# First graph of a four-layer graph network: adjacency loaded only in its transposed form, row sums taken by TensorE, and the product with theta held in PSUM until the norms are known

## The chip, the cores and the metric

One Trainium2 chip, all 8 cores. Each core works on two of the sixteen graphs, alone and with the same program. The metric is the device time of the slowest core in microseconds, lower is better.

## The reference

x is (16, 1024, 256) and adj (16, 1024, 1024) of zeros and ones, both float32. Four layers follow one another, each with a residual and a layer norm:

```python
def gated(x, adj, theta, W_h, W_t, b_t):          # layers 0 and 2
    norm = ((adj.sum(-1) + 1e-6) ** -0.5)[..., None]      # layer 0: of |adj|
    f_hom = (adj @ ((x @ theta) * norm)) * norm
    f_het = x @ W_h
    gate = sigmoid(x @ W_t + b_t)
    return elu(gate * f_hom + (1 - gate) * f_het)
def chain(h, adj, W, conv_w, conv_b):             # layer 1
    a = adj / (adj.sum(2) + 1e-9)
    curr = out = h @ W.T                          # out = conv_w[0] * curr
    ...                                           # three times curr = a @ curr, out += conv_w[k] * curr
    return leaky_relu(out + conv_b)
def last(x, adj, weight, bias):                   # layer 3
    return adj @ (x @ weight) + bias
x = layernorm(x + layer(x))                       # after each
```

## The kernel before

A graph is cut into T = 8 tiles of 128 rows. Each core runs eight steps, ORDER = (layer 0, slot 0), (layer 0, slot 1), (layer 1, slot 0) and so on; slot is which of its two graphs. Step.place is the step's number; place 0 is the step that the change is about, and place 1 is layer 0 of the second graph.

A step of a gated layer goes: x is turned by TensorE (`turn`, `turned`), four pairs of tiles. It is kept as a high part of 32 bits rounded to TensorE's fp32r format and a low part, the remainder (`xt_hi`, `xt_lo`), as are the weights (`w_hi`, `w_lo`). So a product of x with a 256-column weight is six matmuls for a tile (two halves of the 256 features, three pairs of parts). `through_weights` does one tile: theta and W_h side by side (512 columns, L462), then W_t for the logits (256 columns, L476). ScalarE copies the W_h half to `side` (L703) and writes the high part of theta's product times the norm (`high_part`, L677), VectorE adds the bias (`logits`, L825) and writes the low part (`remainder`, L832). Then `product` multiplies the adjacency by high and low parts: eight output tiles t, each a sum over eight blocks m (L524). The first three output tiles are begun together, block by block, the others one after the other; VectorE reads each finished one (`read_last`, L873 in a gated layer), and between them TensorE turns the next step's x.

The adjacency stays on the core for all layers, as `adj` in fp32r, transposed, since a block is TensorE's stationary operand. In layer 0 it comes through five staging buffers (`stage_adj`). The list PASSED sets the order of its loads, all issued by SyncE's queue: for each slot eight tiles of rows, then eight of the transposed matrix, 512 KB each. A buffer is loaded again when its readers are done (`stage_free`). Of a row tile, ScalarE takes the sums of absolute values (`degrees`, L583), and VectorE a mask that collects the sign bits and the low bits which fp32r would lose (`mask`, L778; the first one L784). A transposed tile is copied to `adj` (`copy_tile`, L767 on VectorE, L591 on ScalarE); COPIES and LOOKS say at which place in each engine's order. The collected bits are summed to one mark for each partition (`mark`, ScalarE L597), TensorE adds the marks up (`add_marks`, L427), VectorE makes a flag of it (`find_flag`, L791), and every engine that cares reads it: where it is set a slow, general path is taken, which these inputs do not take. `end_sums` (L632) then copies the sums for the other layers. GpSimd makes the norms (degree + 1e-6) ** -0.5 for two tiles at a time (`find_norms`, L999 and L1002) as soon as the degrees are there, and `high_part` waits for them.

Every engine has its own program in a fixed order and waits on semaphores. A wait holds all that stands behind it on its engine. Small and later loads (the second graph's x, the second layer's weight) are put between the adjacency loads by their number n.

Of the kernel before, what the change touches and what calls it, by code (L numbers as in the profile page):

```python
# [19 lines left out]
P = 128  # L20
# [20 lines left out]
WEIGHTS = ("L0_gnn_theta", "L0_gnn_W_h", "L0_gnn_W_t", "L1_gnn_W", "L2_gnn_theta", "L2_gnn_W_h", "L2_gnn_W_t",  # L41
           "L3_gnn_weight")
FIRST_PLACE = (0, 3, 0, 4)
PLACE = (0, 1, 2, 3, 0, 1, 2, 4)
# [3 lines left out]
WIDE = 2  # L48
# [13 lines left out]
MARK_BEFORE = (6, 5)  # L62
MARKS_AFTER = (6, 6)
# [7 lines left out]
LOOKS = ({(0, False, 0): [0, 1], (0, False, 1): [2, 3], (0, False, 2): [4], (0, False, 3): [5], (0, False, 4): [6],  # L71
          (0, False, 5): [7]},
# [51 lines left out]
def gnn_stack(nc, x, adj_rows, adj_t, weights, small, out):  # L124
# [9 lines left out]
    with ExitStack() as ctx:  # L134
# [36 lines left out]
        ones = sb("ones", [P, 2], F32R)  # L171
# [12 lines left out]
        first_weights = gate[:, 0:FIRST * K, :].rearrange("p (j k) d -> p j k d", k=K)  # L184
# [3 lines left out]
        def weight_f32(j):  # L188
            if j < FIRST:
                return first_weights[:, j]  # L190
            return second_weight if j < EARLY else late_weights[:, j - EARLY]
# [6 lines left out]
        marks_ps = turn_ps[0][0:1, 0, 0:1]  # L198
# [3 lines left out]
        load_wide = sem("load_wide")  # L202
        load_logit = sem("load_logit")
# [5 lines left out]
        reload_rows = [sem(f"reload_rows{s}") for s in range(SLOTS)]  # L209
        rows_summed = [sem(f"rows_summed{s}") for s in range(SLOTS)]  # L210
        reload_pass = [sem(f"reload_pass{s}") for s in range(SLOTS)]
        reload_adj = [sem(f"reload_adj{s}") for s in range(SLOTS)]
        end_normalised = sem("end_normalised")
        stored = sem("stored")
# [31 lines left out]
        act_degree = signal("act_degree", {0: T})  # L246
# [17 lines left out]
        pool_shifted = signal("pool_shifted", {0: PAIRS})  # L264
        pool_norm = signal("pool_norm", {0: PAIRS})
# [11 lines left out]
        by_dve = [sum(tiles.values(), []) for tiles in COPIES]  # L277
# [25 lines left out]
        def x_bank(step, t):  # L303
            return x_banks(step)[t % len(x_banks(step))]
# [15 lines left out]
        PASSED = [(s, whole, m) for s in range(SLOTS) for whole in (adj_rows, adj_t) for m in range(T)]  # L320
# [24 lines left out]
        def _(sp):  # L345
# [3 lines left out]

            load_half_x(0, 0)  # L350
            sp.dma_start(first_weights[:, 0:WIDE], weights[:, 0:WIDE]).then_inc(load_wide, 16)
            sp.dma_start(first_weights[:, WIDE:FIRST], weights[:, WIDE:FIRST]).then_inc(load_logit, 16)
# [3 lines left out]
            def stage_free(s, whole, m):  # L356
                if whole is adj_rows:
                    sp.wait_ge(dve_masked.sem, dve_masked.at(STEPS[s], m + 1))
                    sp.wait_ge(act_degree.sem, act_degree.at(STEPS[s], m + 1))
                else:  # L360
                    sp.wait_ge(*copied(s, m))
                sp.sem_inc(waits_apart, 1)

            for n, (s, whole, m) in enumerate(PASSED):
# [3 lines left out]
                if n == 2 * T - 1:  # L368
                    load_half_x(1, 0)
                if n == 2 * T + 1:  # L370
                    load_half_x(1, 1)
                if n == 2 * T + 3:
                    sp.dma_start(second_weight, weights[:, FIRST]).then_inc(load_second, 16)
                if n == 1:
                    load_half_x(0, 1)
# [23 lines left out]
        def _(pe):  # L399
# [36 lines left out]

            def through_weights(step, t):
# [6 lines left out]
                if t == 0:  # L444
# [3 lines left out]
                    else:  # L448
                        pe.wait_ge(w_lo_made, (WIDE, None, MATRICES - 1, MATRICES - 1)[step.layer])
# [16 lines left out]
                if step.gated:  # L466
                    if step.place == 0 and t == 0:

                        pe.wait_ge(w_lo_made, FIRST)

# [10 lines left out]
            def bank_free(step, stage, t):  # L481
                n = stage * T + t - PRODUCT_BANKS
                if stage == 0 and t == 1 and step.gated:
# [53 lines left out]
            def before_products(step):  # L537
                for t in range(T):
                    through_weights(step, t)
                    if step.place == 0 and t == TURNED_FIRST - 1:  # L540
                        for u in range(TURNED_FIRST, PAIRS):
# [622 lines left out]
```

## Time and profile before

| | |
|---|---|
| runs, median (lowest to highest) | 339.46 us (339.25 to 339.47) |
| the profiled execution, its own time | 340.34 us |
| its span, slowest core (5) | 338.2 us (cores: 333.0 to 338.2) |
| busy TensorE / VectorE / ScalarE / GpSimd | 90% / 68% / 46% / 44% |
| TensorE in slices 1 to 8 of 40, tenths | 2 7 8 7 8 9 8 8 |
| DMA in slices 1 to 11 of 40, tenths | 6 9 8 7 9 9 6 3 4 7 5 |
| first graph's adjacency | 16 tiles of 512 KB, then 16 for the second |

A slice is 8.5 us. Times of rows are us from the start of the core's span. An idle time in brackets is that of the engine ahead of the row, with what ended it. TensorE's busy time counts matmuls that overlap, so the spacing of their starts is what a matmul costs. The profiled execution is 0.9 us above the median of the others.

### The profile page before, as it was taken

The page shows a single profiled execution, that of the slowest core. Times are in us where ns is not written, and L with a number is a line of the kernel's source. Part 1 is how long each engine was busy: PE and PEld are TensorE (multiplying, and loading weights), DVE is VectorE, ACT ScalarE, POOL GpSimd, SP SyncE. Part 2 cuts the span into 40 slices and gives each one's busy share as a digit, 9 for nine tenths or more (in the row PEclk, how much of TensorE's full clock was granted, in tenths as well). Part 3 has the DMA queues.
Part 4 walks back from the last instruction along what each step waited for, and adds up shares of the span by engine and source line. Part 5 has one row for each costly group of instructions (what it writes and reads, how often), then busy time and mean ns, then how long its engine had stood idle before and what let it go on. Part 6 is the DMA issues. An engine that isn't in the chain of part 4 may idle for free.

```text
span 338.2 us, 6088 instructions; the slowest of 8 cores (333.0 to 338.2 us)
## 1 busy us (share of the span) xinstructions
PE 303.7 (90%) x2244; PEld 287.4 (85%) x2244; DVE 231.2 (68%) x483; ACT 155.3 (46%) x337; POOL 149.4 (44%) x236
## 2 busy tenths in 40 slices
PE   2787898879895999999999999999999999799992
PEld 1676797757885999999999999989998999799991
DVE  0679479887899777438874445784598649977452
ACT  2678136686475344202533211375266626533622
POOL 0115057783587840001881000533656365984732
PEclk9999879999999799999999999999999999999998
DMA  6987996347500000000000000000000000000131
GB/s 189 309 292 195 278 323 236 123 145 245 210 0 2 2 0 2 0 2 2 1 2 0 2 0 2 0 4 0 2 0 3 0 2 0 1 2 2 43 144 68
DMA packets 6947, 23.93 MB, mean 71 GB/s; under 512 B 768, under 2 KB 1152, under 8 KB 6656
## 3 DMA queue, kind: packets, MB, share of 16 engines
q1 hardware_dynamic: 6912, 23.47, 21.8%
q8 instruction: 22, 0.36, 0.4%
q14 instruction: 13, 0.11, 0.1%
HBM read 21.37 MB, written 2.10 MB: 69 GB/s over the span
## 4 chain that ended last, share of the span: by engine, by line
PE 49%; DVE 23%; DMA 9%; POOL 7%; issue 5%; ACT 4%; SPq 1%; DVEq 0%; POOLq 0%; ACTq 0%
PE product_ps L524 36%; PE x_ps L462 5%; DMA stage_adj<-in_adj_t 5%; DVE y L902 5%; DMA stage_adj<-in_adj_rows 4%; DVE y L898 3%; DVE abs_adj L778 3%; PE product_ps L462 2%; DVE f_lo L832 2%; PE turn_ps L419 2%; PE product_ps L476 2%; POOL mixed L1028 2%; DVE xt_lo L817 2%; PE logit_ps L476 2%; DVE stats L916 1%
## 5 line engine op out<-in xcount | busy, mean ns | idle before, releaser
L524 PE MATMUL product_ps<-f_hi,adj 128*128 128x256 f32 x768 | 191.4, 289 | 5.0 <-DVE adj L767 2.3
L524 PE MATMUL product_ps<-f_lo,adj 128*128 128x256 f32 x768 | 187.8, 284 | 0.0
L524 PEld LDWEIGHTS product_ps<-f_hi,adj 128*128 128x128 f32 x768 | 148.7, 194 | 7.0 <-issue 4.5
L524 PEld LDWEIGHTS product_ps<-f_lo,adj 128*128 128x128 f32 x768 | 148.8, 194 | 0.0
L1035 POOL TENSOR_SCALAR rstd<-mean_var 128x2 f32<-128x2 f32 x32 | 8.8, 276 | 119.0 <-DVE mean_var L921 118.5
L652 ACT ACTIVATE x<-y,shift,rstd 128x256 f32<-128x256 f32 x63 | 34.2, 594 | 27.7 <-POOL shift L1041 27.7
L572 ACT ACTIVATE xt_hi<-turn_ps 128x512 fp32r<-128x512 f32 x32 | 18.9, 596 | 59.0 <-PE turn_ps L419 59.0
L832 DVE SCALAR_TENSOR_TENSOR f_lo<-product_ps,norms,f_hi 128x256 fp32r<-128x256 f32 x40 | 19.2, 479 | 27.4 <-ACT f_hi L738 25.7
L462 PE MATMUL x_ps<-w_hi,xt_hi 128*128 128x512 f32 (+1 forms) x80 | 29.6, 370 | 4.0 <-DVE w_lo L927 1.9
L817 DVE TENSOR_TENSOR xt_lo<-turn_ps,xt_hi 128x512 fp32r<-128x512 f32 x32 | 21.8, 684 | 13.7 <-ACT xt_hi L572 13.7
L738 ACT ACTIVATE f_hi<-product_ps,norms 128x256 fp32r<-128x256 f32 x32 | 14.5, 471 | 35.7 <-PE product_ps L524 35.7
L846 DVE SCALAR_TENSOR_TENSOR side<-product_ps,norms,side 128x256 f32<-128x256 f32 x48 | 22.6, 474 | 9.7 <-PE product_ps L524 9.7
L462 PE MATMUL x_ps<-w_lo,xt_hi 128*128 128x512 f32 (+1 forms) x80 | 29.2, 364 | 0.0
L462 PE MATMUL x_ps<-w_hi,xt_lo 128*128 128x512 f32 (+1 forms) x80 | 28.8, 360 | 0.0
L1025 POOL TENSOR_TENSOR mixed<-mixed,gate 128x512 f32<-128x512 f32 x16 | 21.1, 1318 | 15.4 <-DVE mixed L873 15.4
L419 PE MATMUL turn_ps<-identity,x 128*128 128x128 f32 x128 | 19.8, 283 | 8.2 <-DMA x<-in_x 6.7
L1028 POOL TENSOR_TENSOR mixed<-mixed,side 128x512 f32<-128x512 f32 x16 | 24.8, 1549 | 1.3
L1039 POOL TENSOR_TENSOR rstd<-rstd,minus_half 128x2 f32<-128x2 f32 x32 | 23.1, 723 | 2.7
L873 DVE SCALAR_TENSOR_TENSOR mixed<-product_ps,norms,side 128x256 f32<-128x256 f32 x32 | 14.7, 473 | 12.5 <-PE product_ps L524 12.3
L583 ACT ACTIVATE f_hi<-stage_adj 128x1024 fp32r<-128x1024 f32 x16 | 17.0, 1064 | 12.6 <-DMA stage_adj<-in_adj_rows 12.6
L419 PEld LDWEIGHTS turn_ps<-identity,x 128*128 128x128 f32 x128 | 15.3, 146 | 8.5 <-issue 7.5
L902 DVE SCALAR_TENSOR_TENSOR y<-expo,y 128x512 f32<-128x512 f32 x16 | 21.8, 1363 | 0.5
(93 smaller groups left out, 529.6 us busy)
## 6 DMA issues: line engine op xcount, KB each, us to landing
stage_adj<-in_adj_rows SPq DMA_DIRECT2D x16, 512.0 KB, 9.4
stage_adj<-in_adj_t SPq DMA_DIRECT2D x16, 512.0 KB, 5.4
x<-in_x SPq DMA_DIRECT2D x4, 512.0 KB, 10.6
stage_adj<-in_weights SPq DMA_DIRECT2D x1, 1024.0 KB, 5.1
out<-x SPq DMA_DIRECT2D x1, 1024.0 KB, 4.1
out<-x SPq DMA_DIRECT2D x3, 256.0 KB, 2.5
gate<-in_weights SPq DMA_DIRECT2D x1, 512.0 KB, 6.6
constants<-in_small SPq DMA_DIRECT2D x1, 258.5 KB, 7.7
```

The source lines that it names most:

```text
L419: last = nc.tensor.transpose(turn_ps[u % 2][:, k, t * P:(t + 1) * P], xs[s][:, 2 * u + t, k * P:(k + 1) * P], identity[:, :])
L462: last = nc.tensor.matmul(x_bank(step, t)[:, 0:width * D], x_part[:, k, tile], w_part[:, k, first:first + width, :], start=n == 0, stop=n ...
L524: last = nc.tensor.matmul(product_bank(step, stage, t), block, f, start=(m == 0 and part is f_hi), stop=(m == T - 1 and part is f_lo))
L572: nc.scalar.activation(xt_hi[:, :, 2 * u * P:(2 * u + 2) * P], turn_ps[u % 2][:, :, :], ACT.Copy).then_inc(act_xt_hi.sem, 1)
L652: last = nc.scalar.activation(xs[step.slot][:, t, :], y_buffer(step, u)[:, t % 2, :], ACT.Identity, scale=rstd[:, t:t + 1], bias=shift[:, ...
L817: nc.vector.tensor_tensor(xt_lo[:, :, at], turn_ps[u % 2][:, :, :], xt_hi[:, :, at].bitcast(F32), ALU.subtract).then_inc(dve_xt.sem, 1)
L832: nc.vector.scalar_tensor_tensor(f_lo[:, b, t, :], source, scale, f_hi[:, b, t, :].bitcast(F32), ALU.mult, ALU.subtract).then_inc(dve_f.se ...
L846: nc.vector.scalar_tensor_tensor(side[:, t, :], source, norms[:, s, CONV + stage + 1, t:t + 1], side[:, t, :], ALU.mult, ALU.add).then_inc ...
L902: nc.vector.scalar_tensor_tensor(to, expo[:, u % 2], -1.0, to, ALU.add, ALU.add).then_inc(dve_y.sem, 1)
L1025: nc.gpsimd.tensor_tensor(mixed[:, u % 2], mixed[:, u % 2], pair(gate, u), ALU.mult).then_inc(pool_mul.sem, 1)
L1028: nc.gpsimd.tensor_tensor(mixed[:, u % 2], mixed[:, u % 2], pair(side, u), ALU.add).then_inc(pool_mix.sem, 1)
L1039: nc.gpsimd.tensor_tensor(at, at, minus_half[:, 0:2], ALU.pow).then_inc(pool_rstd.sem, 1)
```

## The change

It concerns the first graph in layer 0 only, and what shares names with it.

- The eight row tiles of slot 0 are not loaded. The masks are taken from the transposed tiles as they pass.
- In-degrees are found by TensorE: a matmul of a 128x128 matrix of ones with each transposed tile, 2 x 512 columns, summed over the eight tiles in two banks (`add_columns`). That gives the sums of all rows, on every partition; VectorE picks the diagonal of each 128 columns with the identity and an accumulator (`find_degrees`), so the sum of a row is on its partition.
- The order of the products is W_t, W_h for each tile, and after all of them theta for each tile (`first_weight_stage`). The eight results of theta's product stay in four banks. DEGREES_BEHIND says behind which tile's product each column sum stands.
- All eight norms are found in one go after the flag and the sums (`find_first_norms`), then high and low parts follow.
- Tiles 1, 3 and 5 are copied by ScalarE, the others by VectorE. The first weights are three loads of 256 KB to three places, theta's behind the second adjacency tile; the second half of x is loaded ahead of the adjacency.

```diff
-WEIGHTS = ("L0_gnn_theta", "L0_gnn_W_h", "L0_gnn_W_t", "L1_gnn_W", ...
+WEIGHTS = ("L0_gnn_W_t", "L0_gnn_W_h", "L0_gnn_theta", "L1_gnn_W", ...
-COPIES = ({5: [0], 6: [1], 7: [2], 8: [3, 4, 5, 6, 7]}, {3: [0], 4: [1], 5: [2], 6: [3], 8: [4, 5]})
-ACT_COPIES = ([], [6, 7])
+COPIES = ({}, {3: [0], 4: [1], 5: [2], 6: [3], 8: [4, 5]})
+ACT_COPIES = ([1, 3, 5], [6, 7])
+FIRST_COPIES = [0, 2, 4, 6, 7]
+DEGREES_BEHIND = ({3: [0, 1], 4: [2], 5: [3], 6: [4], 7: [5]}, {0: [6], 1: [7]})
+SUMS_FOUND_BEHIND = 4
-LOOKS = ({(0, False, 0): [0, 1], (0, False, 1): [2, 3], (0, False, 2): [4], (0, False, 3): [5], (0, False, 4): [6],
-          (0, False, 5): [7]},
+LOOKS = ({},
-        marks_ps = turn_ps[0][0:1, 0, 0:1]
+        marks_ps = product_ps[2][0:1, 0:1]
+        sums_ps = (turn_ps[1][:, :, :].rearrange("p k n -> p (k n)"), product_ps[0][:, :])
+        theta_ps = (turn_ps[0][:, :, :].rearrange("p k n -> p (k n)"), logit_ps, x_ps[0], x_ps[1])
-        PASSED = [(s, whole, m) for s in range(SLOTS) for whole in (adj_rows, adj_t) for m in range(T)]
+        PASSED = [(s, whole, m) for s, whole in ((0, adj_t), (1, adj_rows), (1, adj_t)) for m in range(T)]
             load_half_x(0, 0)
-            sp.dma_start(first_weights[:, 0:WIDE], weights[:, 0:WIDE]).then_inc(load_wide, 16)
-            sp.dma_start(first_weights[:, WIDE:FIRST], weights[:, WIDE:FIRST]).then_inc(load_logit, 16)
+            load_first_weight(0)
+            load_first_weight(1)
+            load_half_x(0, 1)
...
+            def add_columns(m):
+                if m == 0:
+                    pe.wait_ge(dve_xt.sem, dve_xt.at(STEPS[0], PAIRS))
+                pe.wait_ge(*copied(0, m))
+                for half in range(2):
+                    last = nc.tensor.matmul(sums_ps[half], ones[:, :], adj[0][:, m, half * 2 * D:(half + 1) * 2 * D],
+                                            start=m == 0, stop=m == T - 1)
+                last.then_inc(pe_sums, 1)
+            def first_weight_stage():                                # TensorE
+                step = STEPS[0]
+                for t in range(T):
+                    if t % 2 == 0:
+                        pe.wait_ge(dve_xt.sem, dve_xt.at(step, t // 2 + 1))
+                    if t == 0:
+                        pe.wait_ge(w_lo_made, 1)
+                    if t >= 2:
+                        pe.wait_ge(dve_logit.sem, dve_logit.at(step, t - 1))
+                    through_one(step, t, logit_bank(step, t), HEAD_PLACE).then_inc(pe_logit.sem, 1)
+                    if t == 0:
+                        pe.wait_ge(w_lo_made, 2)
+                    if t >= 2:
+                        pe.wait_ge(act_side, t - 1)
+                    through_one(step, t, x_ps[t % 2][:, 0:D], TAIL_PLACE).then_inc(pe_side, 1)
+                    if t == TURNED_FIRST - 1:
+                        for u in range(TURNED_FIRST, PAIRS):
+                            turn(step, u)
+                    for m in DEGREES_BEHIND[0].get(t, []):
+                        add_columns(m)
+                for t in range(T):
+                    if t == 0:
+                        pe.wait_ge(w_lo_made, FIRST)
+                    if t == 1:
+                        pe.wait_ge(dve_logit.sem, dve_logit.at(step, T - 1))
+                    if t in (2, 3):
+                        pe.wait_ge(act_side, T - 3 + t)
+                    through_one(step, t, x_bank(step, t), THETA_PLACE).then_inc(pe_x.sem, 1)
+                    for m in DEGREES_BEHIND[1].get(t, []):
+                        add_columns(m)
+                    if t == SUMS_FOUND_BEHIND:
+                        pe.wait_ge(dve_logit.sem, dve_logit.at(step, T))
+                        add_marks(step)
+                read_flag(step)
...
+            for t in range(T):                                       # ScalarE
+                act.wait_ge(pe_side, t + 1)
+                nc.scalar.activation(side[:, t, :], x_ps[t % 2][:, 0:D], ACT.Copy).then_inc(act_side, 1)
+                if t >= 1:
+                    tanh(STEPS[0], t - 1)
+                if t == TURNED_FIRST - 1:
+                    for u in range(TURNED_FIRST, PAIRS):
+                        turned(STEPS[0], u)
+                if t == TURNED_FIRST:
+                    act.wait_ge(load_first[2], 16)
+                    split_weights([2])
+                if t in (3, 5, 7):
+                    copy_tile(STEPS[0], t - 2)
+            tanh(STEPS[0], T - 1)
+            mark(STEPS[0])
+            end_sums(STEPS[0])                                       # waits for dve_degree, T
+            for t in range(T):
+                act.wait_ge(pe_x.sem, pe_x.at(STEPS[0], min(t + T // 2 + 1, T)))
+                if t >= T // 2:
+                    act.wait_ge(dve_f.sem, dve_f.at(STEPS[0], t - T // 2 + 1))
+                high_part(STEPS[0], t)                               # t == 0 waits for first_norm
...
+            def first_weight_stage():                                # VectorE
+                dve.wait_ge(load_bias, 16)
+                for t in range(T):
+                    logits(step, t)
+                    if t == TURNED_FIRST - 1:
+                        for u in range(TURNED_FIRST, PAIRS):
+                            turned(step, u)
+                    if t == TURNED_FIRST + 1:
+                        split_weights([2])
+                    if t in FIRST_COPIES and t < T - 1:
+                        copy_tile(step, t)
+                    mask(step, t)
+                    if t == T - 1:
+                        copy_tile(step, t)
+            def find_degrees(step):                                  # behind find_flag
+                dve.wait_ge(pe_sums, T)
+                for t in range(T):
+                    at = slice((t % 4) * P, (t % 4 + 1) * P)
+                    if t >= 2:
+                        dve.wait_ge(dve_degree, t - 1)
+                    nc.vector.scalar_tensor_tensor(picked[:, t % 2, :], sums_ps[t // 4][:, at], 0.0, identity[:, :],
+                                                   ALU.add, ALU.mult,
+                                                   accum_out=sums[:, step.slot, 0, t:t + 1]).then_inc(dve_degree, 1)
...
+            def find_first_norms(step):                              # GpSimd, behind the last gates
+                pool.wait_ge(act_sums.sem, act_sums.at(step, 1))
+                at = norms[:, step.slot, ABS_NORM, :]
+                nc.gpsimd.tensor_scalar(at, sums[:, step.slot, 0, :], DEGREE_EPS, None, ALU.add)
+                nc.gpsimd.tensor_tensor(at, at, minus_half[:, :], ALU.pow).then_inc(first_norm, 1)
```

## Rows read from the trace of the kernel before

**Rows 1.** Chain of waits, core 5, 5.9 to 46 us: start, length, what.

```profile
...
21.70 0.48 DVE f_lo L832
...
32.80 9.39 DMA stage_adj<-in_adj_t
...
43.05 3.21 PE product_ps L524 x13
```

**Rows 2.** VectorE in order of time, cores 1, 5, 6: start, length, line, operation.

```profile
...
43.86 0.48 DVE L873 SCALAR_TENSOR_TENSOR mixed<-product_ps,norms,side 128x256 f32<-128x256 f32 x1
...
48.11 0.48 DVE L873 SCALAR_TENSOR_TENSOR mixed<-product_ps,norms,side 128x256 f32<-128x256 f32 x1
...
42.88 0.48 DVE L873 SCALAR_TENSOR_TENSOR mixed<-product_ps,norms,side 128x256 f32<-128x256 f32 x1
...
```

**Rows 3.** Spans and granted clock of the cores.

```profile
...
core 1: 333.8 us, clock 0.987
...
core 5: 338.2 us, clock 0.982
core 6: 333.0 us, clock 0.981
...
```

**Rows 4.** Busy time by stretch, core 5: engines, granted clock, DMA share, GB/s.

```profile
...
34.00:36.00 2.00, 2.00 (x10) 1.81 (x9) 0.25 (x1) 1.05 (x3) 0.00 (x0) 0.51 0.87 270
...
```

**Rows 5.** ScalarE in order of time, core 5.

```profile
...
12.41 0.19 ACT L583 ACTIVATION_READ_ACCUMULATOR f_hi<-stage_adj 128x1 f32 x1
...
29.76 0.44 ACT L703 ACTIVATE side<-product_ps 128x256 f32<-128x256 f32 x1
...
30.38 0.49 ACT L638 ACTIVATE gate<-gate 128x256 f32<-128x256 f32 x1
...
37.38 0.21 ACT L632 ACTIVATE sums<-sums 128x8 f32<-128x8 f32 x1 [0.34 <-issue]
...
86.82 1.06 ACT L591 ACTIVATE adj<-stage_adj 128x1024 fp32r<-128x1024 f32 x1 [0.21 <-DMA stage_adj<-in_adj_t]
...
```

**Rows 6.** ScalarE, core 5, the third tile's arrival.

```profile
...
17.81 1.06 ACT L583 ACTIVATE f_hi<-stage_adj 128x1024 fp32r<-128x1024 f32 x1 [1.63 <-DMA stage_adj<-in_adj_rows]
...
```

**Rows 7.** TensorE in order of time, core 5.

```profile
...
10.52 0.77 PE L462 MATMUL x_ps<-w_hi,xt_hi 128*128 128x512 f32 x1 [1.91 <-DVE w_lo L927]
...
13.44 0.41 PE L476 MATMUL logit_ps<-w_lo,xt_hi 128*128 128x256 f32 x1
13.65 0.41 PE L476 MATMUL logit_ps<-w_hi,xt_lo 128*128 128x256 f32 x1
...
25.22 0.28 PE L476 MATMUL logit_ps<-w_lo,xt_hi 128*128 128x256 f32 x1
25.34 0.28 PE L476 MATMUL logit_ps<-w_hi,xt_lo 128*128 128x256 f32 x1
...
32.10 0.19 PE L427 MATMUL turn_ps<-marks,ones 128*1 128x1 f32 x2 [1.82 <-ACT abs_adj L597]
...
```

**Rows 8.** VectorE in order of time, core 5.

```profile
...
22.19 1.29 DVE L817 TENSOR_TENSOR xt_lo<-turn_ps,xt_hi 128x512 fp32r<-128x512 f32 x2
23.39 1.22 DVE L778 SCALAR_TENSOR_TENSOR abs_adj<-stage_adj,abs_adj 128x1024 int32<-128x1024 int32 x1
24.52 0.42 DVE L825 TENSOR_TENSOR gate<-logit_ps,constants 128x256 f32<-128x256 f32 x1
24.86 0.47 DVE L832 SCALAR_TENSOR_TENSOR f_lo<-product_ps,norms,f_hi 128x256 fp32r<-128x256 f32 x1
...
32.04 0.68 DVE L767 CAST adj<-stage_adj 128x1024 fp32r<-128x1024 f32 x1
...
```

**Rows 9.** GpSimd in order of time, core 5, norms of a later graph.

```profile
...
163.32 0.26 POOL L1010 TENSOR_SCALAR norms<-sums 128x8 f32<-128x8 f32 x1
163.66 1.66 POOL L1013 TENSOR_TENSOR norms<-norms,minus_half 128x8 f32<-128x8 f32 x1
...
```

**Rows 10.** TensorE in order of time, core 1.

```profile
...
40.59 0.35 PE L524 MATMUL product_ps<-f_hi,adj 128*128 128x256 f32 x1 [1.16 <-DVE adj L767]
...
```

More of the change, by code:

```diff
@@ L274, in gnn_stack @@
         pool_shift = signal("pool_shift", every(PAIRS))
-        by_dve = [sum(tiles.values(), []) for tiles in COPIES]
+        by_dve = [FIRST_COPIES, sum(COPIES[1].values(), [])]
         dve_copied = [sem(f"dve_copied{s}") for s in range(SLOTS)]
@@ L434, in read_flag, with through_one @@
                 pe.reg_load(odd[step.slot], odd_graph[0:1, step.slot:step.slot + 1])
+            def through_one(step, t, bank, place):
+                tile = slice(t * P, (t + 1) * P)
+                parts = [(x_part, w_part, k) for k in range(K)
+                         for x_part, w_part in ((xt_hi, w_hi), (xt_hi, w_lo), (xt_lo, w_hi))]
+                for n, (x_part, w_part, k) in enumerate(parts):
+                    last = nc.tensor.matmul(bank, x_part[:, k, tile], w_part[:, k, place, :],
+                                            start=n == 0, stop=n == len(parts) - 1)
+                return last
@@ L482, in bank_free @@
                 n = stage * T + t - PRODUCT_BANKS
+                if step.place == 0 and t < 3:
+                    if t == 0:
+                        pe.wait_ge(dve_degree, T)
+                    if t == 2:
+                        pe.wait_ge(dve_flag.sem, dve_flag.at(step, 1))
+                    return
                 if stage == 0 and t == 1 and step.gated:
@@ L539, in before_products @@
                     through_weights(step, t)
-                    if step.place == 0 and t == TURNED_FIRST - 1:
-                        for u in range(TURNED_FIRST, PAIRS):
-                            turn(STEPS[0], u)
                     if step.layer == 0 and t == MARKS_AFTER[step.slot]:
@@ L704, in _ @@
                     high_part(step, t)
-                    if step.place == 0 and t == TURNED_FIRST - 1:
-                        for u in range(TURNED_FIRST, PAIRS):
-                            turned(step, u)
                     if step.gated and t >= 1:
@@ L928, in split_weights @@
                                             w_hi[:, :, PLACE[j], :].bitcast(F32), ALU.subtract).then_inc(w_lo_made, 1)
+            def first_weight_stage():
+                step = STEPS[0]
+                dve.wait_ge(load_bias, 16)
[20 more added lines that the diff above has]
+                                                   accum_out=sums[:, step.slot, 0, t:t + 1]).then_inc(dve_degree, 1)
             nc.vector.memset(ones[:, :].bitcast(F32), 1.0).then_inc(ones_set, 1)
             turned(STEPS[0], 0)
-            split_weights(range(WIDE))
+            split_weights([0])
             turned(STEPS[0], 1)
-            split_weights(range(WIDE, FIRST))
-            dve.wait_ge(load_bias, 16)
+            split_weights([1])
+            first_weight_stage()
+            find_flag(STEPS[0])
+            find_degrees(STEPS[0])
+            for t in range(T):
+                remainder(STEPS[0], 0, t, x_bank(STEPS[0], t)[:, 0:D], norm_of(STEPS[0], t))
             for step in STEPS:
                 before = step.before()
-                for t in range(T):
+                for t in range(T) if step.place else ():
                     for tile in looked_at(step, False, t):
@@ L953, in _ @@
                         take_sums(step)
-                    if step.place == 0 and t == TURNED_FIRST - 1:
-                        for u in range(TURNED_FIRST, PAIRS):
-                            turned(step, u)
                     if before is not None and t in residual_places(step):
                         residual(before, 2 + residual_places(step).index(t))
-                if step.layer == 0:
+                if step.place == 1:
                     for m in COPIES[step.slot][T]:
@@ L1095, in _ @@
                         first_term(step, u)
-                    if step.layer == 0 and u + 1 < PAIRS:
-                        find_norms(step, u + 1)
+                    if step.place == 1 and u + 1 < PAIRS:
+                        find_second_norms(step, u + 1)
                     if step.place == 1 and u == 0:
```

120 lines of the change are left out of this document (73 added, 47 removed).

## The prediction

> **What bounds the kernel now.** I read the cores' spans first, then the chain of waits up to 46 us, then the engines in order of time over the head of the run (everything before the first graph's adjacency product is read), at last the granted clock there. The chain [rows 1] has one long wait in the head: an adjacency tile issued at 32.80 lands 9.39 us later, and the first product stands for it; here TensorE ends its wait at 43.05. So on this core loads do bound a part of the head. I needed a milestone from which the rest of the run is rigid. It is VectorE's fourth read of the first product (L873, bank of t = 3). It starts at 48.11 on core 5, 43.86 on core 1 and 42.88 on core 6 [rows 2]; the spans are 338.2, 333.8 and 333.0 [rows 3]. The rest is 290.1, 289.9 and 290.1 us: what the head gains or loses reaches the end one for one. The change touches nothing behind that read except that the second graph's loads begin earlier; so the question is when that read starts.
>
> **What it removes.** Eight row tiles, 4.19 MB; at the 270 GB/s of one stretch [rows 4] 15.5 us of transfer. Gone as well are eight ScalarE sums; ScalarE gets three tile copies of 1.06 instead [rows 5]. The eight masks of VectorE stay, now on the transposed tiles.
>
> **When the tiles come.** Bytes ahead of and with the third tile are the same 3,456 KB in both orders (the second half of x and theta's matrix are among them), and it landed by 17.81 [rows 6]; from it, with 2.1 us for a tile and the smaller loads between, I take 12.4, 14.4, 17.8, 19.9 and 22 for the first five. The sixth is issued when tile 0 is masked, 13.8. The seventh and eighth need tile 1's copy and tile 2's mask, about 20.8 and 21; with 1.9 us at least (512 KB at that rate) and 9.4 at most they are there at 23 to 30.5. Below VectorE wants them at 28 and 30.5, so transfers cease to bound, or cost up to 2 us if the 9.4 holds.
>
> **The head, TensorE.** It starts when one matrix is split instead of two, 0.6 us before 10.52: 9.9. Two tiles by two products by six matmuls at half clock, 0.215 apart (13.44 to 13.65), are 5.15; then eight transposes, 0.75: 15.8. At full clock six matmuls of 256 columns, 0.12 apart (25.22 to 25.34), are 0.72, a tile 1.44, a column sum (two of 512 columns) 0.47 [rows 7]. Tiles 2 and 3 end at 18.7. Now the program's order bites. Column sum 1 stands behind tile 3's side product and waits for ScalarE's copy of tile 1, which stands behind the same tile's side copy and a tanh: 0.2 to notice, 0.3, 0.3, 1.06 and 0.1 [rows 5] make 2.0, of which 1.5 are left after column sum 0. Column sums 3 and 5 do the same behind tiles 5 and 7, 2.0 each. So column sum 5 ends at 18.7 + 4 x 1.44 + 6 x 0.47 + 1.6 + 2.0 + 2.0 = 32.9. Five theta products and two column sums follow before the marks: 32.9 + 3.6 + 0.94 = 37.5.
>
> **VectorE beside it.** After xt_lo's second pair at 17.7 it issues seven masks of 1.13, six logits of 0.34, four copies of 0.60, a split of 0.60 (spacings of starts, [rows 8]; copies and splits are as long as xt_lo's, of which two take 1.29): 12.9, so 30.6, and 1.1 of waiting for tile 6's logits behind TensorE's wait: 31.7 to 32.3. Its cover is TensorE; were TensorE's waits gone, VectorE would set column sum 7 at 31.2 to 32.3. ScalarE's mark comes at 33.8, behind copy 5 and tanh; neither is late.
>
> **The new chain, which nothing covers.** Before, norms were found pair by pair beside the products. Now all of it comes after the marks: marks and flag 0.45; eight reads of PSUM with an accumulator; ScalarE's read of the flag, branch and copy of the sums; GpSimd's add and power on 128x8; high part; remainder; matmul. The 0.34 idle ahead of the sums' copy at 37.38 [rows 5] is the low bound of the branch, 0.76 with the tanh that hid part of it the high one; I take 0.6, then 0.21 for the copy and 0.2 to GpSimd. GpSimd: 0.26 + 0.08, then 1.66 for the power of 128x8 [rows 9]. High part and remainder, 0.48 each [rows 1], 0.25 for hand-overs. Sum 4.2. GpSimd's gates of the last pair are done by then, and in ScalarE's queue only high parts stand behind this wait.
> The 128x128 read with an accumulator is not in the trace. Nearest are VectorE's reads of PSUM: 0.34 spacing for 256 columns, 0.60 for 512 [rows 8], thus 0.21 for 128 and some 0.27 for the three-operand form, an estimate; ScalarE pays 0.19 for a read of its accumulator. Bounds 0.21 and 0.47 each; I take 0.35, so 2.8 for eight (1.7 to 3.8).
> The Trainium skill, page "VectorE: DVE Perf Modes", section "Two Vector instructions with no wait between them", says that a VectorE operation which also writes an accumulator is two instructions. No row here shows one on VectorE. By that rule the eight reads are sixteen instructions, nearer 3 us than 1.7; the gain below nothing would not come back by it.
> The product starts at 37.5 + 0.45 + 2.8 + 4.2 = 44.9.
>
> **The clock.** TensorE's wait of 1.82 before the marks at 32.10 [rows 7] was followed by the lower level, 1.2 GHz: 0.51 granted in 34 to 36 [rows 4], 0.215 spacing, about 3.4 us of it, which costs 1.7. The new order has waits of 2.0 at 24.6 and 30.4, just before the theta products that are on the path, so 0 to 1.7; I take 1.0. After theta's last product (39.7) TensorE waits 5 us for the norms, so the product starts at the lower level: 1.5 more. Before, the product's seventh block (43.05) was slowed as well, which is in 48.11.
>
> **To the milestone.** Three banks together are 48 matmuls, 5.74, plus 1.5. Core 1 had 2.5 from the end of that group (40.59 + 0.72, [rows 10]) to the fourth read (behind three reads and the second graph's first mask). 44.9 + 1.0 + 5.74 + 1.5 + 2.5 = 55.6 against 48.11: +7.5. Against this execution's own 340.34 that is 347.8. The execution is 0.88 above the runs' median of 339.46; its slowest core was late by the one slow tile, and the other cores' lower milestones say that the loss counted from this core is, if anything, too small. The median after is then 339.46 + 7.5 = 347.0. I take 346.6, with 0.4 off for the second graph's tiles, which are there before VectorE and ScalarE ask.
> Cheap ends together: reads 1.7, clock 0 in the theta products, branch 0.34: -2.3 and -0.2, 344.1; if TensorE is also never held by ScalarE's copies (31.2 for column sum 7, 33.9 for the marks), 3.6 less: 340.5. Dear ends: reads +1, clock +0.7, a late tile +2: 350.3.
>
> **Rivals.**
> *Transfers govern the head* (the faster side). If ScalarE and TensorE run ahead of the tiles, the start is the last tile (about 27 to 29), mask and copy 1.9, column sum 0.5, marks and flag 0.45, reads 2.8, chain 4.2: 38.8. The milestone is then 38.8 + 5.74 + 2.5, with or without 1.5: 47.1 to 48.5, and the time 338.5 to 339.9, say 338.7. It decides when the product starts before 38.4 to 39.9. For it: the 9.39 of [rows 1], four tiles' waits fewer. Against it: the theta products are only begun after eight tiles' logits and side products and all of VectorE's 12.9 us, which the masks, not the tiles, fill; and five of them stand before the marks. [...] Chance 0.10.
> *No change*: transfers hidden, the serial chain paid by the removed wait, product at about 39 to 40, 339.5. It needs the same freedom as the first with every price at its middle. Chance 0.04.
> *A mild loss*: copies do not hold TensorE, or the clock stays up and the reads are cheap: 341 to 344.3. For it: one wait that was followed by the lower level is thin ground, and TensorE's work alone would end sooner. Chance 0.24.
> *The forecast*: both the ping-pong with ScalarE and the serial chain, 344.3 to 350: 0.62.
>
> **How the numbers follow.** 346.6 is the likeliest. The range is 341.5 to 349.5: it leaves out the first two and a tail above. A change under 0.2%, 0.7 us, can't be told here from none. Faster 0.11, same 0.04, slower 0.85.
>
> **What would show it.** Right: three waits of TensorE for ScalarE's adjacency copies, 1.5 to 2 us each, between 19 and 33; marks near 37.5; eight VectorE reads of 128x128 taking 1.7 to 3.8; the first product matmul at 43 to 46, the granted clock near 0.5 behind it; the fourth read at 53 to 56; 290 us from there to the end. Wrong: VectorE or the engines idle for adjacency tiles up to the last mask, or a product started before 40, or a rest of clearly less than 289 because the second graph no longer waits for tiles.

## The result: 2.5% slower

348.35 us (median of 5, 347.62 to 356.03) against 339.47 us before (339.25 to 339.82). The ratio is 1.0254, 95% interval 1.0224 to 1.0285. One of the five runs was disturbed; ratios, here and below, leave such runs out, and medians do not. The profiled execution took 348.26 us. The forecast was 346.6 us in a range of 341.5 to 349.5.

The page of the changed kernel: the span, busy times, granted clock and DMA share in 40 slices of 8.7 us, and the DMA queue.

```profile
span 346.5 us, 6191 instructions; the slowest of 8 cores (341.6 to 346.5 us)
...
PE 309.3 (89%) x2308; PEld 294.9 (85%) x2308; DVE 230.6 (67%) x496; ACT 150.2 (43%) x324; POOL 146.2 (42%) x230
...
PEclk9998969999999699999999999999999999999998
DMA  7985701254830000000000000000000000000031
...
q1 hardware_dynamic: 5904, 19.27, 17.3%
...
```

Traffic fell from 23.5 to 19.3 MB, and TensorE's busy share hardly moved. The three cores' spans that stand beside [rows 3], with core 4 as the slowest now:

```profile
...
core 1: 341.6 us, clock 0.981
...
core 4: 346.5 us, clock 0.971
...
core 6: 344.8 us, clock 0.976
...
```

The chain of waits on core 4 through the head, from 6 to 62 us (start, length, what); it answers to [rows 1]:

```profile
...
3.05 10.82 DMA stage_adj<-in_adj_t
...
18.81 0.95 ACT adj L679
...
24.58 0.95 ACT adj L679
...
31.88 0.95 ACT adj L679
...
38.10 0.12 PE product_ps L451 x2
...
40.56 4.19 issue
44.76 7.77 PE product_ps L615 x44
...
```

After the first tile, which the chain reaches at 13.9, no tile is in it. In its place stand three copies by ScalarE, each with TensorE waiting, and a stretch of 4.19 us put down to issue. That stretch is the wait for the norms, as the rows of the three other engines below show. The longest waits from 8 to 37 us name the first part:

```profile
...
PE turn_ps L477 <- ACT adj L679: 5.5, 3, 2.1
DVE gate L945 <- DMA constants<-in_small: 3.3, 1, 3.3
...
DVE adj L887 <- DMA stage_adj<-in_adj_t: 0.9, 1, 0.9
```

TensorE's waits for ScalarE's copies are 5.5 us here and 4.7 to 4.9 on the other cores. On this core VectorE waits for data only at the start, for the bias and for tile 0. The chain of the norms itself, on VectorE, then ScalarE, then GpSimd (they answer to [rows 8], [rows 5] and [rows 9]):

```profile
...
31.95 0.69 DVE L887 CAST adj<-stage_adj 128x1024 fp32r<-128x1024 f32 x1
38.25 0.15 DVE L911 TENSOR_SCALAR odd_graph<-product_ps 1x1 int32<-1x1 f32 x1 [5.62 <-PE product_ps L451]
38.33 0.27 DVE L1075 SCALAR_TENSOR_TENSOR picked<-turn_ps,identity 128x128 f32<-128x128 f32 x1
38.53 0.07 DVE L1075 DVE_READ_ACCUMULATOR picked<-turn_ps,identity 128x1 f32 x1
...
39.80 0.07 DVE L1075 DVE_READ_ACCUMULATOR picked<-product_ps,identity 128x1 f32 x1
...
40.01 0.07 DVE L1075 DVE_READ_ACCUMULATOR picked<-product_ps,identity 128x1 f32 x1
44.17 0.48 DVE L952 SCALAR_TENSOR_TENSOR f_lo<-turn_ps,norms,f_hi 128x256 fp32r<-128x256 f32 x1 [4.08 <-ACT f_hi L777]
...
55.30 0.48 DVE L993 SCALAR_TENSOR_TENSOR mixed<-product_ps,norms,side 128x256 f32<-128x256 f32 x1
...
```

```profile
...
41.15 0.21 ACT L729 ACTIVATE sums<-sums 128x8 f32<-128x8 f32 x1 [6.99 <-issue]
43.66 0.47 ACT L777 ACTIVATE f_hi<-turn_ps,norms 128x256 fp32r<-128x256 f32 x1 [2.30 <-POOL norms L1152]
...
```

```profile
...
41.55 0.26 POOL L1149 TENSOR_SCALAR norms<-sums 128x8 f32<-128x8 f32 x1 [7.62 <-ACT sums L729]
41.89 1.67 POOL L1152 TENSOR_TENSOR norms<-norms,minus_half 128x8 f32<-128x8 f32 x1
```

The flag is found at 38.25. Eight reads follow, each with its accumulator read, until 40.08. ScalarE's copy of the sums comes only at 41.15, GpSimd's power ends at 43.56, the remainder at 44.65, and the product starts at 44.76. The fourth read of the product, the milestone of [rows 2], is at 55.30. Granted clock, core 4, beside [rows 4] (columns as there):

```profile
...
26.00:28.00 2.00, 2.00 (x11) 1.91 (x10) 0.31 (x2) 0.00 (x0) 0.00 (x0) 0.50 0.62 154
...
42.00:44.00 2.00, 0.00 (x0) 0.00 (x0) 0.00 (x0) 0.34 (x1) 1.56 (x1) 0.77 0.00 0
44.00:46.00 2.00, 1.24 (x6) 1.27 (x7) 1.83 (x5) 2.00 (x7) 0.00 (x0) 0.50 0.00 0
46.00:48.00 2.00, 2.00 (x11) 2.00 (x11) 1.40 (x4) 1.72 (x4) 0.00 (x0) 0.50 0.00 0
48.00:50.00 2.00, 2.00 (x12) 2.00 (x12) 0.00 (x0) 0.00 (x0) 0.00 (x0) 0.53 0.00 0
50.00:52.00 2.00, 2.00 (x20) 2.00 (x19) 0.00 (x0) 0.00 (x0) 0.00 (x0) 1.00 0.03 8
...
```

One of the waits for a copy was followed by the lower level (26 to 28), and the wait for the norms by 5 us of it: the product's matmuls start 0.215 apart up to 49.8.

Averages over the eight cores, from the same rows of each (us from the span's start; the last column is the span less the fourth read):

| kernel | marks | product starts | fourth read | rest |
|---|---|---|---|---|
| before | 30.9 | 34.0, with waits for tiles | 45.8 | 289.8 |
| changed | 36.0 | 42.7 | 52.9 | 290.9 |

The head lost more than the table says: TensorE's first product with a weight starts at 8.4 on average in the changed kernel and at 10.4 in the one before, so 2.0 us that were gained at the start are lost again on the way.

### The profile page after: what moved, and what is told of

It reads as the page before. It is cut to its first block, busy times and chain, and to the rows that moved or that the text cites. A ratio compares the mean times of both kernels' runs of the same rounds, so it can differ in the third digit from the quotient of the medians.

```text
span 346.5 us, 6191 instructions; the slowest of 8 cores (341.6 to 346.5 us)
## 1 busy us (share of the span) xinstructions
PE 309.3 (89%) x2308; PEld 294.9 (85%) x2308; DVE 230.6 (67%) x496; ACT 150.2 (43%) x324; POOL 146.2 (42%) x230
## 4 chain that ended last, share of the span: by engine, by line
PE 56%; DVE 19%; POOL 6%; DMA 6%; issue 5%; ACT 5%; SPq 1%; DVEq 0%; POOLq 0%; ACTq 0%
PE product_ps L615 38%; DMA stage_adj<-in_adj_t 6%; PE x_ps L550 5%; DVE y L1022 4%; DVE y L1018 3%; PE product_ps L550 3%; PE turn_ps L443 2%; PE x_ps L466 2%; PE product_ps L560 2%; POOL mixed L1189 2%; PE logit_ps L560 1%; DVE xt_lo L937 1%; DVE abs_adj L898 1%; DVE f_lo L952 1%; DVE mixed L993 1%
## 5 line engine op out<-in xcount | busy, mean ns | idle before, releaser
L749 ACT ACTIVATE x<-y,shift,rstd 128x256 f32<-128x256 f32 x63 | 34.1, 594 | 28.2 <-POOL shift L1202 28.2
L660 ACT ACTIVATE xt_hi<-turn_ps 128x512 fp32r<-128x512 f32 x32 | 18.8, 595 | 63.4 <-PE turn_ps L443 63.4
L952 DVE SCALAR_TENSOR_TENSOR f_lo<-product_ps,norms,f_hi 128x256 fp32r<-128x256 f32 x38 | 18.2, 480 | 27.2 <-ACT f_hi L858 25.6
L858 ACT ACTIVATE f_hi<-product_ps,norms 128x256 fp32r<-128x256 f32 x32 | 14.5, 471 | 35.2 <-PE product_ps L615 35.2
L1179 POOL TENSOR_SCALAR gate<-gate 128x512 f32<-128x512 f32 x16 | 11.0, 686 | 39.0 <-ACT gate L735 39.0
L550 PE MATMUL x_ps<-w_hi,xt_hi 128*128 128x512 f32 (+1 forms) x68 | 24.0, 353 | 1.6 <-issue 1.6
L550 PE MATMUL x_ps<-w_lo,xt_hi 128*128 128x512 f32 (+1 forms) x68 | 23.8, 349 | 0.0
L550 PE MATMUL x_ps<-w_hi,xt_lo 128*128 128x512 f32 (+1 forms) x68 | 23.7, 348 | 0.0
```

Source lines behind the costliest of these rows:

```text
L550: last = nc.tensor.matmul(x_bank(step, t)[:, 0:width * D], x_part[:, k, tile], w_part[:, k, first:first + width, :], start=n == 0, stop=n ...
L660: nc.scalar.activation(xt_hi[:, :, 2 * u * P:(2 * u + 2) * P], turn_ps[u % 2][:, :, :], ACT.Copy).then_inc(act_xt_hi.sem, 1)
L749: last = nc.scalar.activation(xs[step.slot][:, t, :], y_buffer(step, u)[:, t % 2, :], ACT.Identity, scale=rstd[:, t:t + 1], bias=shift[:, ...
L952: nc.vector.scalar_tensor_tensor(f_lo[:, b, t, :], source, scale, f_hi[:, b, t, :].bitcast(F32), ALU.mult, ALU.subtract).then_inc(dve_f.se ...
```

## The experiments

Each was timed beside the kernel before on one chip; there are three groups, on three chips, and the changed kernel was not timed again in any. Ratios are to the kernel before and have 95% intervals; a median can be set beside 348.35 only roughly. Where an interval overlaps that of the changed kernel (1.0224 to 1.0285), what the edit gave on the path is shown by the rows, and what it gave in the time is not. The theory: the loss is the waits of TensorE's order, the serial chain of the norms, and the product's start at the lower clock. The rivals: transfers still govern the head; or the clock is nearly all of it. Each group's averages are in a table at the end of this section.

**Column sums later.**

```diff
-DEGREES_BEHIND = ({3: [0, 1], 4: [2], 5: [3], 6: [4], 7: [5]}, {0: [6], 1: [7]})
+DEGREES_BEHIND = ({5: [0, 1, 2], 7: [3, 4]}, {1: [5], 2: [6], 3: [7]})
```

> The changed kernel with the column sums placed later in TensorE's order (0, 1, 2 behind tile 5, 3 and 4 behind tile 7, 5 to 7 behind theta's tiles 1 to 3), so that none waits for ScalarE's copy of the same place. Serial head (my theory: the loss is the waits of TensorE's order plus the chain of the norms): TensorE's three waits of 1.7 to 2.1 us vanish, VectorE's masks set the pace, marks 4 us earlier (38.0 to 34), 344.3 us, about 4 below the changed kernel. Transfers govern (rival 1): VectorE and ScalarE still wait for tiles, no change, 348. Clock (rival 2: the loss is mainly matmuls at the lower level): 0 to 1 us from the first stage.

343.55 us, ratio 1.0103 (1.0061 to 1.0146). The three waits are gone on every core and the marks come 4.1 us earlier on average. More than half of the loss above the kernel before lay in where the column sums stood. VectorE now sets the pace (core 0, in order of time):

```profile
...
27.14 1.21 DVE L898 SCALAR_TENSOR_TENSOR abs_adj<-stage_adj,abs_adj 128x1024 int32<-128x1024 int32 x1
28.27 0.41 DVE L945 TENSOR_TENSOR gate<-product_ps,constants 128x256 f32<-128x256 f32 x1
28.60 1.21 DVE L898 SCALAR_TENSOR_TENSOR abs_adj<-stage_adj,abs_adj 128x1024 int32<-128x1024 int32 x1
29.73 1.11 DVE L887 CAST adj<-stage_adj 128x1024 fp32r<-128x1024 f32 x1
32.62 0.14 DVE L911 TENSOR_SCALAR odd_graph<-product_ps 1x1 int32<-1x1 f32 x1 [1.77 <-PE product_ps L451]
...
```

VectorE's masks and copies follow without a gap up to 30.8; the last column sum and one of theta's products stand between that copy and TensorE's marks at 32.4.

**Marks earlier.**

```diff
-SUMS_FOUND_BEHIND = 4
+SUMS_FOUND_BEHIND = 1
```

> The changed kernel with the marks' matmul behind theta's tile 1 instead of tile 4. Serial head: three theta products of 0.72 us leave the path, product starts 2.1 us earlier, 346.2 us; TensorE's wait for the norms shrinks from 4.2 to about 2.1 us by the six thetas behind the marks, so up to 1.5 more if the clock then stays up. Transfers govern: no change. Clock: only the second part.

345.44 us, ratio 1.015 (1.0101 to 1.0198). The marks come 1.9 us earlier and the product too; TensorE's wait for the norms is 2.04 instead of 4.19 on all cores, as on core 7:

```profile
...
42.85 0.53 PE L615 MATMUL product_ps<-f_hi,adj 128*128 128x256 f32 x1 [2.04 <-issue]
...
```

From product start to fourth read the average fell from 10.2 to 9.4 us, since the lower level did not follow on all cores: on cores 0 and 5 it was 8.3.

**Power in two pieces.**

```diff
-                nc.gpsimd.tensor_tensor(at, at, minus_half[:, :], ALU.pow).then_inc(first_norm, 1)
+                for tiles in (slice(0, 2), slice(2, T)):
+                    nc.gpsimd.tensor_tensor(at[:, tiles], at[:, tiles], minus_half[:, tiles],
+                                            ALU.pow).then_inc(first_norm, 1)
...
-                if step.place == 0 and t == 0:
-                    act.wait_ge(first_norm, 1)
+                if step.place == 0 and t in (0, 2):
+                    act.wait_ge(first_norm, 1 + t // 2)
```

> The changed kernel with GpSimd's power cut in two, tiles 0 and 1 first. Serial head: the 128x8 power of 1.67 us becomes a 128x2 one of 0.72 on the path and the other six hide behind the first blocks, 0.9 us less, 347.4 us. Both rivals: no change.

347.13 us, ratio 1.02 (1.0155 to 1.0245). From marks to product 5.79 us instead of 6.73 on every core: the 0.9 is exact there. In the time the edit alone is 1.2 us below the changed kernel, but the intervals overlap, so that gain is not shown.

**TensorE kept busy.**

```diff
+                for _ in range(34):
+                    nc.tensor.matmul(product_ps[1][:, 0:D], ones[:, :], adj[0][:, 0, 0:D], start=True, stop=True)
                 read_flag(step)
```

> The changed kernel with 34 matmuls of 256 columns into an unused bank while TensorE waits for the norms (their results are overwritten). Serial head: product starts where it did (4.1 us of the 4.2 us wait are filled), but at the higher level, 3.9 us of half clock less: 1.9 us, 346.4 us. Clock rival: it takes most of the 8.9 us loss, 341 to 343 us. Transfers govern: no change.

346.89 us, ratio 1.0192 (1.0149 to 1.0235). The product started as long after the marks as before, 6.73, and the clock stayed (core 2):

```profile
...
42.00:44.00 2.00, 2.00 (x19) 2.00 (x18) 0.00 (x0) 0.16 (x1) 1.67 (x1) 1.00 0.00 0
44.00:46.00 2.00, 1.83 (x16) 1.65 (x15) 1.66 (x5) 2.00 (x7) 0.00 (x0) 1.00 0.00 0
46.00:48.00 2.00, 2.00 (x20) 2.00 (x18) 1.57 (x5) 1.90 (x5) 0.00 (x0) 1.00 0.00 0
...
```

From its start to the fourth read it took 8.3 us on every core instead of 10.2 on average, so the clock's price is 1.9 us on the path. The time is 1.5 us lower, with intervals that overlap. The clock rival falls: 1.9 us is about a fifth of the loss of 8.9. The marks came 0.7 us later than in the changed kernel, as on three cores the lower level followed a wait for a copy, which the edit does not touch. The kernel before was not free of it either: on five of its eight cores the lower level was granted between the marks and the fourth read.

**The old order with one load for each tile.** Of the kernel before:

```diff
-COPIES = ({5: [0], 6: [1], 7: [2], 8: [3, 4, 5, 6, 7]}, ...
+COPIES = ({0: [0, 1], 1: [2, 3], 2: [4], 3: [5], 4: [6], 5: [7], 8: []}, ...
-        PASSED = [(s, whole, m) for s in range(SLOTS) for whole in (adj_rows, adj_t) for m in range(T)]
+        PASSED = [(s, whole, m) for s, whole in ((0, adj_t), (1, adj_rows), (1, adj_t)) for m in range(T)]
...
-                r, count = stage_of(step.slot, adj_rows, m)                     # degrees, mask
+                r, count = stage_of(step.slot, adj_rows if step.slot else adj_t, m)
```

> The kernel before, its order of products and its pairwise norms kept, but with the first graph's row tiles not loaded: degrees and masks are taken from the transposed tiles (so the first graph's degrees are column sums, part of the computation is changed), and VectorE copies each tile where it masks it. It has the change's gain in traffic without its serial chain. Serial head: the waits for tiles in the first product go, but VectorE's eight copies now stand ahead of the last remainders, marks near 34, product near 37 and then without a stall, fourth read near 45 to 46: 337 to 338.5 us, 1 to 2.5 below before. Transfers govern: all of what tiles cost comes back, 334 to 335 us.

339.74 us, ratio 1.0009 (0.9994 to 1.0025): no difference, a miss of 1 us or more. Its product has no wait for a tile, but it starts at 36.8 on average instead of 34.0, and the fourth read is at 45.5 against 45.8. What bounds it instead, on TensorE of core 6 (in brackets the idle time and what ended it):

```profile
...
25.18 0.39 PE L476 MATMUL logit_ps<-w_hi,xt_hi 128*128 128x256 f32 x1 [1.42 <-DVE gate L825]
...
33.31 0.19 PE L427 MATMUL turn_ps<-marks,ones 128*1 128x1 f32 x2 [1.82 <-ACT abs_adj L597]
...
```

The copies, once hidden in the wait for tiles, stand in VectorE's order ahead of the logits. The experiment takes away the loads and moves the copies, so it does not price the loads alone. It shows that eight loads fewer, with VectorE's same eight masks, copies and logits in this order, come out level.

**Half the bytes.**

```diff
-                sp.dma_start(stage_adj[:, n % STAGES, :], whole[s, m]).then_inc(staged[n % STAGES], 16)
+                part = slice(0, N if s else N // 2)
+                sp.dma_start(stage_adj[:, n % STAGES, part], whole[s, m, :, part]).then_inc(staged[n % STAGES], 16)
```

and a memset of the other half by GpSimd at the start, which the readers wait for. So the kernel leaves out half of each of the first graph's tiles.

> The changed kernel with only the first 512 of 1,024 columns of each of the first graph's adjacency tiles loaded (the rest is zero, part of the computation is left out), 256 KB instead of 512 a tile. Serial head: VectorE waits only for the bias and the first tile, 0 to 1 us less, 347.4 to 348.3 us. Transfers govern: eight times 1 us of transfer less, 343 us or below.

347.51 us, ratio 1.0234 (1.0205 to 1.0262). The marks stay at 36.4 on average (36.0 in the changed kernel). VectorE's waits for transfers from 6 to 36 us on core 5 were

```profile
...
DVE gate L950 <- DMA constants<-in_small: 0.8, 1, 0.8
...
DVE adj L892 <- DMA stage_adj<-in_adj_t: 0.2, 1, 0.2
```

so 2.1 MB less, with less to wait for, moved nothing behind it. Transfers do not govern the changed head.

**Branch first.** ScalarE waits for the flag, takes its branch, and waits for the degrees inside it:

```diff
-                if s == 0:
-                    act.wait_ge(dve_degree, T)
-                else:
+                if s:
                     act.wait_ge(act_degree, T)
...
                 with act.Else():
+                    if s == 0:
+                        act.wait_ge(dve_degree, T)
```

> The changed kernel with one edit: ScalarE reads the flag and takes its branch first and waits for the degrees inside it. In the changed kernel 1.07 us lie between the last degree (40.08) and the copy of the sums (41.15); with the branch ahead some 0.2 are left. Serial head: marks to product 6.7 becomes 5.8 to 5.9 us, 347.4 us. Clock and transfers: no change, 348.3.

346.63 us, ratio 1.022 (1.0198 to 1.0241). From marks to product 5.70 us on every core instead of 6.73: 1.03, where 0.8 to 0.9 was expected. The time is 1.7 us lower, with intervals that overlap; more than 1.03 can come from the clock, which stayed up on two cores behind the shorter wait (8.3 us from start to fourth read there).

**Three edits together**: later column sums (5 to 7 behind theta's tile 1), marks behind tile 1, power in two pieces.

> The changed kernel with three edits that keep the computation: column sums later (0 to 2 behind tile 5, 3 and 4 behind tile 7, 5 to 7 behind theta's tile 1), marks behind theta's tile 1, power in two pieces. Serial head: VectorE's last copy (30.8) sets the marks at 31.3, chain 5.8, product near 37, TensorE's wait for the norms about 1.5 us so that the clock may stay up: 339.8 us, 341.3 if it falls. Clock rival: 341 to 343. Transfers govern: 346 and above.

339.77 us, ratio 1.0009 (0.9988 to 1.0031): level with the kernel before. TensorE's wait for the norms is 1.1 us and the clock stays up on all cores (8.3 us from start to fourth read).

**All of it**, with branch first and ScalarE copying tiles 1 to 5:

```diff
-ACT_COPIES = ([1, 3, 5], [6, 7])
-FIRST_COPIES = [0, 2, 4, 6, 7]
+ACT_COPIES = ([1, 2, 3, 4, 5], [6, 7])
+FIRST_COPIES = [0, 6, 7]
...
-                if t in (3, 5, 7):
+                if t >= 3:
                     copy_tile(STEPS[0], t - 2)
```

> As the one before, with ScalarE copying tiles 1 to 5 and its read of the flag and branch done before it waits for the degrees. Serial head: VectorE ends 1.2 us earlier and the chain is 0.8 us shorter, product near 35 to 36: 337.8 to 339 us, at or below the kernel before. Clock rival: 341. Transfers govern: 346 and above.

337.56 us (336.76 to 339.29), ratio 0.9952 (0.9928 to 0.9977): faster than both kernels, than the one before by 0.5%. On core 6, VectorE and then ScalarE:

```profile
...
27.40 1.10 DVE L887 CAST adj<-stage_adj 128x1024 fp32r<-128x1024 f32 x1
29.45 0.15 DVE L911 TENSOR_SCALAR odd_graph<-product_ps 1x1 int32<-1x1 f32 x1 [0.95 <-PE product_ps L451]
...
31.21 0.07 DVE L1075 DVE_READ_ACCUMULATOR picked<-product_ps,identity 128x1 f32 x1
33.39 0.48 DVE L952 SCALAR_TENSOR_TENSOR f_lo<-turn_ps,norms,f_hi 128x256 fp32r<-128x256 f32 x1 [2.11 <-ACT f_hi L777]
...
```

```profile
...
31.32 0.21 ACT L729 ACTIVATE sums<-sums 128x8 f32<-128x8 f32 x1 [2.65 <-DVE picked L1075]
32.88 0.47 ACT L777 ACTIVATE f_hi<-turn_ps,norms 128x256 fp32r<-128x256 f32 x1 [1.36 <-POOL norms L1153]
...
```

The last degree is read at 31.28, the sums' copy is at 31.32, and no branch lies between; the first remainder is at 33.39. No core's TensorE waits as much as 0.1 us any more between theta's last product and the adjacency's first. But tiles come back as a limit. On core 3, the slowest, VectorE waited for the last tile, and TensorE for VectorE's copy of it ahead of the last column sum:

```profile
...
28.92 1.23 DVE L898 SCALAR_TENSOR_TENSOR abs_adj<-stage_adj,abs_adj 128x1024 int32<-128x1024 int32 x1 [1.46 <-DMA stage_adj<-in_adj_t]
...
30.80 0.50 PE L477 MATMUL turn_ps<-adj,ones 128*128 128x512 f32 x1 [1.52 <-DVE adj L887]
...
```

The same wait of VectorE was 0.95 us on core 4 and 2.45 on core 7; at most 0.2 on the other five. On core 3 the lower level followed, and theta's products brought the product to 6.03 us behind the marks, against 4.75 on the others.

**The same with tiles 2 and 4 back on VectorE.**

> The best kernel so far with tiles 2 and 4 copied by VectorE again, as in the change (all else of it kept: later column sums, early marks, split power, branch first). Serial head: VectorE's order is 1.2 us longer, marks near 31.1 instead of 30.3, product near 36.1: 338.3 to 338.8 us. If VectorE did not set the pace there, it stays at 337.6.

339.14 us, ratio 0.9995 (0.9968 to 1.0022). The median is 0.3 above the expected range. Marks come 0.9 us later than in the kernel above on average, the fourth read 0.7, and no core's VectorE waits for the last tile. So VectorE's work sets the pace once TensorE's waits are gone, and in the kernel above, with that work shorter, the last tile does on three cores of eight. The two ratios' intervals overlap from 0.9968 to 0.9977, so the difference in the time is likely rather than sure.

| kernel | time | marks | product | fourth read | rest |
|---|---|---|---|---|---|
| column sums later | 343.55 | 31.9 | 38.6 | 48.8 | 291.0 |
| marks earlier | 345.44 | 34.1 | 40.8 | 50.3 | 290.8 |
| power in two pieces | 347.13 | 36.7 | 42.5 | 52.4 | 291.0 |
| TensorE kept busy | 346.89 | 36.7 | 43.4 | 51.7 | 291.2 |
| branch first | 346.63 | 36.2 | 41.9 | 51.6 | 290.6 |
| half the bytes | 347.51 | 36.4 | 43.1 | 53.4 | 290.6 |
| old order, one load | 339.74 | 33.7 | 36.8 | 45.5 | 290.4 |
| three edits together | 339.77 | 31.1 | 36.9 | 45.2 | 290.9 |
| tiles 2, 4 back on VectorE | 339.14 | 31.2 | 36.0 | 44.3 | 290.5 |
| all of it | 337.56 | 30.3 | 35.2 | 43.5 | 290.3 |

The columns are averages over the eight cores.

## Why the prediction was right, point by point

- *The milestone.* The rest behind the fourth read was said to be rigid at 290.1. It was 289.7 to 291.9 on the eight cores, 290.9 on average against 289.8 before. The three cores that the prediction read agreed within 0.2 us; all eight of the kernel before spread from 288.6 to 290.7, so rigid means within some 2 us. In all ten experiments it stayed within 290.3 and 291.2 on average while the read moved by 10 us. The size is off by 1.1 us.
- *Arrivals cease to bound.* Right for the changed kernel, by the waits above and by the half loads. In the kernel with all of it, where VectorE has less work, the last tile bounds again on three cores.
- *TensorE's order.* Column sum 5 ended at 33.6 (32.9 foretold), after waits of 2.07, 1.72 and 1.72 (1.5 to 2.0). Marks 38.0 (37.5), on core 4, the slowest; 36.0 on average. The later column sums gave back the 4 us expected of that.
- *The chain.* Marks to product was 6.73 against 7.45. The eight reads were over-sized, 1.75 us against 2.8; the branch was under-sized, 1.07 against 0.6. The rest of it agreed: power 1.67, parts 0.47 and 0.48. By the Trainium skill, page "VectorE: DVE Perf Modes", section "Two Vector instructions with no wait between them", a VectorE operation that writes an accumulator is two instructions. The trace agrees: each read of 0.27 us has a second instruction of 0.07 behind it. What the prediction made of that, nearer 3 us than 1.7, was wrong: the pairs start 0.21 us apart, its low bound, and eight took 1.75.
- *The clock.* 1.0 was taken for the waits ahead of theta's products. On core 4 one of three waits was followed by the lower level, and tile 6's twelve matmuls, not theta's, took 2.56 instead of 1.44; on the other seven cores none of the 21 waits was. For the product's start 1.5 was taken, and 1.9 was measured on average, 2.2 on core 4.
- *The milestone's time.* 55.6 foretold for the slowest core, 55.30 measured. That it is so close is in part luck, for four misses nearly cancel. The column sums began at 17.1, not at 18.7: x landed at 4.5 on core 4, against 6.7 on the core that the prediction had read, and TensorE's first product with a weight stood at 8.15, not 9.9. From there to the marks it took 20.9 us, where 18.8 and 1.0 for the clock were foretold. The chain was 0.7 shorter. From the product's start to the read it took 10.5 against 9.7, nearly all of it the clock.
- *The number.* 7.5 us were put on the median, less 0.4 for the second graph's earlier tiles. That step was wrong: the gain did not come. On the contrary the rest grew by 1.1. TensorE's waits for the second graph's last tiles were 0.7 us on average before and 1.1 after, so at most 0.4 of the 1.1 is accounted for; what makes the other 0.7 stays open. The forecast was 1.75 us low, and the terms of that can be read off. The rest on the slowest core gave 1.1 (291.2 against 290.1) and the missing gain 0.4. The kernel before had its profiled execution 0.88 above its median, and the changed one 0.09 below: the loss counted between medians is 1.0 larger than between these two executions, and the prediction put the executions' difference on the median. Against that stand 0.3 of the milestone and 0.4 of what lies outside the span (348.26 less 346.5, before 340.34 less 338.2). The sum is 1.8.

In the experiment with one load for each tile the marks, the product and the fourth read came where they were expected (33.7, 36.8 and 45.5 on average, against 34, 37 and 45 to 46), and the time missed by over 1 us. What failed is the step from the read to the time: the kernel before reads at 45.8 on average, so there were 0.3 us to gain. The expected 1 to 2.5 us would fit its slowest core's 48.11 alone.

## What to carry to other kernels

Freed traffic is worth only what an engine waited for it, and here VectorE's work filled the same time; when two copies were taken off VectorE, the last tile bound three cores again, so look at the waits anew after each edit. A result that every later instruction needs (norms, a flag) costs its whole latency when it is found at the end, so take branches and register reads ahead of the wait, cut the last operation to what the first consumer needs (GpSimd's power, 0.94 us less), and keep independent work for TensorE behind it. When an engine's order puts a consumer right behind the place where the producer's turn begins, place it a step or two later: here moving the column sums took 4.1 us off the way to the marks.

## What the runs showed of the hardware

VectorE reads 128 columns of PSUM with an accumulator at 0.21 us from start to start, no more than the slope of the plain reads gives. GpSimd's power on 128x8 takes 1.66 to 1.67 us and on 128x2 0.72; reading a flag and branching on ScalarE cost 1.0 us when it stood behind the last wait. TensorE's waits of 2.04 us for the norms were followed by the lower level on six cores and not on two (in the marks-earlier kernel), those of 1.1 us on none of eight (three edits together), those of 3.16 us on six of eight (branch first), those of 3.25 us on seven of eight (power in two pieces), and those of 4.2 us on all twenty-four of the changed kernel, the one with later sums and the one with half the bytes. The length of the wait alone does not tell: in the kernel with all of it a wait of 1.52 us was followed by it on core 3 and one of 2.54 us on core 7 was not. What is counted is the time from the product's start to the fourth read: 8.3 us where the clock stayed, 9.6 to 10.9 where it did not.
